# Keys transposed in the input, gates as rows, low weights on GpSimd, and one queue's transfers in a new order

**Profile.** How to read it: one execution, slowest core, us unless ns; L and a number is a source line. 1 busy time by engine, 2 the same in 40 slices (tenths; PEclk the granted TensorE clock), 3 DMA queues, 4 the chain that set the end, 5 groups by cost and what they waited for, 6 DMA issues and landing times.

```text
span 252.5 us, 4801 instructions
## 1 busy us (share of the span) xinstructions
PE 186.5 (74%) x1473; PEld 145.5 (58%) x1473; DVE 158.1 (63%) x445; ACT 121.8 (48%) x333; POOL 130.6 (52%) x155
## 2 busy tenths in 40 slices
PE   1999558642677586799798989988799999997100
PEld 0778546431455263687657767866578888885000
DVE  2787055481667899969785989888154555544024
ACT  2251592742566966778357553512255655553000
POOL 6798920371724727893775617723014444444354
PEclk9997555555555557999859997999999999999755
DMA  6949994999999502044001000112344433210095
GB/s 188 355 135 353 408 445 125 328 228 364 262 329 302 146 4 80 25 150 166 3 21 63 4 0 3 64 39 69 89 123 125 126 108 102 70 55 30 9 291 201
DMA packets 26601, 37.78 MB, mean 150 GB/s; under 512 B 2764, under 2 KB 19920, under 8 KB 26448
## 3 DMA queue, kind: packets, MB, share of 16 engines
q1 hardware_dynamic: 15584, 24.16, 28.8%
q10 hardware_dynamic: 9120, 9.10, 13.2%
q0 software_dynamic: 1872, 4.22, 4.8%
HBM read 23.55 MB, written 14.83 MB: 152 GB/s over the span
## 4 chain that ended last, share of the span: by engine, by line
PE 48%; DVE 20%; ACT 9%; issue 9%; DMA 7%; POOL 4%; SPq 1%; ACTq 0%; DVEq 0%; POOLq 0%
PE pM L1251 8%; PE pQ L1229 8%; PE pU L1188 8%; PE pD L1202 5%; PE pQ L1106 5%; DVE Z L785 5%; ACT Z L543 5%; PE pO L1122 3%; DVE ex L728 3%; PE pT L1211 2%; DMA Z<-ys 2%; DMA x_sb<-x 2%; PE pT L1064 1%; DVE wmax L707 1%; DMA xs<-xrow,slot 1%
## 5 line engine op out<-in xcount | busy, mean ns | idle before, releaser
L460 POOL DMA_INDIRECT ys<-w_ex,kT x23 | 22.6, 983 | 40.9 <-DVE w_ex L965 40.9
L543 ACT ACTIVATE Z<-Z,a_tm 128x128 f32<-128x128 f32 x128 | 40.1, 388 | 7.5 <-POOL Z L425 7.5
L1188 PE MATMUL pU<-x2T,up 128*128 128x256 f16 x264 | 39.5, 309 | 4.6 <-DVE w_up L936 4.6
L432 POOL TENSOR_TENSOR hst<-hst,half 128x16 f32<-128x16 f32 x8 | 24.2, 3027 | 35.7 <-DVE hst L804 35.7
L1188 PEld LDWEIGHTS pU<-x2T,up 128*128 128x128 f16 x264 | 28.0, 110 | 13.5 <-DVE w_up L936 5.4
L785 DVE SCALAR_TENSOR_TENSOR Z<-pQ,Z 128x512 f32<-128x512 f32 x32 | 20.6, 686 | 15.3 <-ACT Z L543 10.8
L1106 PE MATMUL pQ<-qk,kT 32*128 32x128 f32 x256 | 27.4, 375 | 3.6 <-DVE Z L785 3.6
L1106 PEld LDWEIGHTS pQ<-qk,kT 32*128 32x128 f32 x256 | 23.3, 268 | 8.1 <-DVE Z L785 4.3
L1122 PE MATMUL pO<-Z,va 128*32 128x128 f32 x256 | 14.7, 367 | 16.9 <-DVE Z L785 16.9
L965 DVE TENSOR_SCALAR w_ex<-pM,kT 128x256 f32<-128x256 f32 x23 | 11.1, 484 | 24.0 <-PE pM L1251 24.0
L1202 PE MATMUL pD<-w_dn,w_up 128*128 128x256 f32 (+1 forms) x96 | 25.6, 392 | 0.0
(11 more groups left out here) (174 smaller groups left out, 356.8 us busy)
## 6 DMA issues: line engine op xcount, KB each, us to landing
xs<-pad ACTq DMA_DIRECT2D x5, 1677.0 KB, 16.5
Z<-m_rows SPq DMA_DIRECT2D x16, 512.0 KB, 4.9
kT<-xs SPq DMA_DIRECT2D x23, 129.0 KB, 2.1
w_ex<-up_ex SPq DMA_DIRECT2D x4, 704.0 KB, 12.0
wd_ex<-down_ex SPq DMA_DIRECT2D x1, 2048.0 KB, 18.2
Z<-ys SPq DMA_DIRECT2D x8, 256.0 KB, 4.8
x_sb<-x SPq DMA_DIRECT2D x8, 128.0 KB, 4.6
w_up<-up SPq DMA_DIRECT2D x2, 512.0 KB, 6.0
```

Of the source, the lines that this page charges most:

```text
L432: link(pool.tensor_tensor(hst[:, r, 4, :], hst[:, r, 3, :], half[:, :], ALU.pow))
L460: pool.indirect_dma_start(out=ys[:, :], out_offset=bass.IndirectOffsetOnAxis(ap=to, axis=0), in_=y_ex[:, j % YR, :], in_offset=None, bound ...
L543: last = act.activation(Z[:, n % ZB, i, :], Z[:, n % ZB, i, :], ACT.Exp, bias=a_tm[:, h:h + 1], scale=-1.0)
L1188: last = pe.matmul(pU[n % 2][:, w * TOK:(w + 1) * TOK], up16[:, c, a, w, kk, :], x2T[:, g % 2, part_x, kk, :], start=(kk == 0 and i == 0), ...
```

**Starting point.**

- Time, median of 3: 254.48 us (254.14 to 254.59)
- Profiled execution, its own time: 254.78 us
- Its span: 252.5 us
- TensorE busy: 186.5 us (74%)
- VectorE busy: 158.1 us (63%)
- GpSimd busy: 130.6 us (52%)
- ScalarE busy: 121.8 us (48%)
- Moved by DMA: 37.78 MB

**Reference program.**

```python
xn, v = layernorm(x), ctx                       # q = xn, k = v = ctx
ig, fg = [q,k,v] @ Wi + bi, [q,k,v] @ Wf + bf   # 16 gates each per token
F      = cumsum(log_sigmoid(fg))
log_D  = F[t] - F[s] + ig[s]  for s <= t;  M = max over s;  D = exp(log_D - M)
C      = (q @ k.T / 4) * D
h      = (C / max(|sum C|, exp(-M))) @ v
x1     = x + ln_scale * normalized(h per head)
x2     = layernorm(x1)
top2   = two largest of softmax(x2 @ gate_w.T)
y      = sum over top2 of p * proj_e(silu(fc1_e x2) * fc2_e x2)
out    = x1 + y + sigmoid(x2 @ shared_gate_w.T) * shared_expert(x2)
```

**Patch.** The keys come transposed as an input of their own, so TensorE transposes the queries only. The gates come out as rows, 32 rows per sequence (16 of them used), and running sums and maxima are taken along the rows by VectorE; there are three sets of sequences in place of two. The low part of the experts' weights goes from VectorE to GpSimd, with one more ScalarE pass that scales the whole weights; of the shared expert's weights it stays on VectorE. The tokens' weights in the table rows move from VectorE to GpSimd. The padding goes from ScalarE's queue to SyncE's, in ten pieces, and SyncE's other transfers are cut and ordered by a list SP_AT. The first two sequences take their inverse root by two ScalarE functions in place of GpSimd's power. All lists of ticks are new; the new ones have finer ticks.

```diff
-FILLS = 5
+FILLS = 10
...
-SETS = [(0, 2), (2, 8)]
+SETS = [(0, 2), (2, 6), (6, 8)]
+ROWS = 32
+EARLY = 2
...
+SP_AT = dict(fill=[52, 105, 118, 127, 145, 183, 204, 214, 223, 238], up=[61, 68, 115, 142], mrow=[67, 114, 174],
+             ex=[73, 160, 253, 267], Z=[81, 87, 93, 99, 136, 154, 168, 192, 198, 232, 247, 261, 281, 298, 321, 331],
+             dn=[175], dx=[275, 287, 292, 304], xg=[607, 610, 613, 616, 619, 622, 625, 628, 631, 634, 637, 640, 666,
+             676, 685, 695, 704, 714, 723, 732, 742, 751, 761], yt=[873, 876, 879, 882, 885, 888, 891, 894])
...
+                sp.dma_start(k_sb[:, b], keys[b]).then_inc(in_k[b], 16)
+            for b in range(SETS[1][0], B):
                 sp.dma_start(ctx_sb[:, b, :], ctx_in[b]).then_inc(in_c[b], 16)
-            for i in range(PIECES):
-                c0, c1 = piece(i)
-                sp.dma_start(w_up[:, c0:c1], up[c0:c1].rearrange("c p w k f -> p c w k f")).then_inc(in_up[0][i], 16)
...
+            def maxima_out(s):
+
+                b0, b1 = SETS[s]
+                sp.wait_ge(M_ok, s + 1)
+                sp.dma_start(m_rows[b0 * ROWS:b1 * ROWS], Mrow[0:rows_of(s), s, :]).then_inc(m_out[s], 16)
...
-                    b0, b1 = SETS[s]
-                    sp.wait_ge(M_ok, s + 1)
-                    sp.dma_start(m_rows[b0 * NH:b1 * NH], Mrow[0:(b1 - b0) * NH, s, :]).then_inc(m_out[s], 16)
                     sp.wait_ge(m_out[s], 16)
...
-            for n in range(UNITS * SETS[0][1]):
-                maxima_in(n)
-            sp.dma_start(w_dn[:, :, :], down).then_inc(in_dn, 16)
-            for i in range(PIECES):
+            def shared_weights(i):
+
+                c0, c1 = piece(i)
+                sp.dma_start(w_up[:, c0:c1], up[c0:c1].rearrange("c p w k f -> p c w k f")).then_inc(in_up[0][i], 16)
+
+            def expert_weights(i):
+
                 sp.dma_start(w_ex[:, i // 2, i % 2, :], up_ex[i]).then_inc(in_up[1][i], 16)
-            sp.dma_start(wd_ex[:, :, :, :], down_ex).then_inc(in_dx, 16)
-            for n in range(UNITS * SETS[1][0], NU):
-                maxima_in(n)
+
+            def expert_down_weights(i):
+
+                lo, hi = NEX * i // PIECES, NEX * (i + 1) // PIECES
+                sp.dma_start(wd_ex[:, lo:hi], down_ex[:, lo:hi]).then_inc(in_dx, 16)
+
+            def fill(i):
+
+                lo, hi = FILL * i // FILLS, FILL * (i + 1) // FILLS
+                if i == 0:
+                    sp.wait_ge(pool_const, 6)
+                sp.dma_start(xs[lo * P:hi * P].rearrange("(i p) c -> p i c", p=P),
+                             pad[:, :].unsqueeze(1).to_broadcast([P, hi - lo, XW])).then_inc(filled, 16)
+
+            for t in range(END):
+                for s in due(t, SP_AT["mrow"]):
+                    maxima_out(s)
+                for n in due(t, SP_AT["Z"]):
+                    maxima_in(n)
+                for i in due(t, SP_AT["up"]):
+                    shared_weights(i)
+                if t in SP_AT["dn"]:
+                    sp.dma_start(w_dn[:, :, :], down).then_inc(in_dn, 16)
+                for i in due(t, SP_AT["ex"]):
+                    expert_weights(i)
+                for i in due(t, SP_AT["dx"]):
+                    expert_down_weights(i)
+                for i in due(t, SP_AT["fill"]):
+                    fill(i)
...
-                pool.wait_ge(qk_in, b + 1)
+                pool.wait_ge(in_k[b], 16)
                 pool.tensor_tensor(kT[:, b].rearrange("p e c s -> p e (c s)"),
-                                   qk[:, b, 2:4].rearrange("p c s -> p (c s)").unsqueeze(1).to_broadcast([P, 2, E]),
+                                   k_sb[:, b].rearrange("p c s -> p (c s)").unsqueeze(1).to_broadcast([P, 2, E]),
...
+            def low_weights(k):
+
+                _, whole, parts = weights_of(NC_SH + k)
+                pool.wait_ge(whi_ok, NC_SH + k + 1)
+                pool.tensor_tensor(parts[1], whole, parts[0], ALU.subtract).then_inc(elo_ok, 1)
+
+            def row_weights(g):
+
+                r = g % 2
+                b0, q0 = GB * g, 2 * r
+                top, mine, whole = (place[:, r, i] for i in range(1, 4))
+                pool.wait_ge(slot_ok, g + 1)
+                if g >= 2:
+                    pool.wait_ge(xs_in[g - 2], 2 * GB * 16)
+                pool.tensor_copy(xrow[:, q0:q0 + GB, :, E].bitcast(I32), tok[:, b0:b0 + GB, :])
+                link(pool.tensor_tensor(mine, top, whole, ALU.mult))
+                link(pool.tensor_tensor(top, whole, mine, ALU.subtract))
+                for c, part in ((0, top), (1, mine)):
+                    last = pool.tensor_tensor(part[:, :, 0:4], part[:, :, 0:4], part[:, :, 4:8], ALU.add)
+                link(last)
+                for c, part in ((0, top), (1, mine)):
+                    last = pool.tensor_tensor(part[:, :, 0:2], part[:, :, 0:2], part[:, :, 2:4], ALU.add)
+                link(last)
+                for c, part in ((0, top), (1, mine)):
+                    last = pool.tensor_tensor(xrow[:, q0:q0 + GB, c, E + 1], part[:, :, 0], part[:, :, 1], ALU.add)
+                last.then_inc(weight_ok, 1)
...
-                pool.wait_ge(hvar_ok, b + 1)
-                link(pool.tensor_tensor(hst[:, r, 4, :], hst[:, r, 3, :], half[:, :], ALU.pow))
...
-                pool.wait_ge(slot_ok, g + 1)
+                pool.wait_ge(weight_ok, g + 1)
...
             def forget_logs(s):
 
-                act.wait_ge(gif_ok, s + 1)
-                n = set_cols(s)
-                link(act.activation(glog[:, 0, n], gif[:, 1, n], ACT.Abs))
-                link(act.activation(glog[:, 1, n], glog[:, 0, n], ACT.Exp, scale=-1.0))
-                act.activation(glog[:, 2, n], glog[:, 1, n], ACT.Ln, bias=1.0).then_inc(glog_ok, 1)
+                n = rows_of(s)
+                row = gate_row[0:n, s, 0, :]
+                act.wait_ge(T_full, T_AT["gates", s])
+                act.wait_ge(in_wg, 32)
+                act.activation(row, pT[0:n, S:2 * S], ACT.Abs, bias=bias_sb[0:n, 1:2]).then_inc(abs_ok, 1)
+                act.wait_ge(abs_ok, s + 1)
+                link(act.activation(row, row, ACT.Exp, scale=-1.0))
+                act.activation(row, row, ACT.Ln, bias=1.0).then_inc(glog_ok, 1)
 
             def gate_columns(s):
                 act.wait_ge(M_full, M_AT["gate_cols", s])
-                n = set_cols(s)
-                act.activation(eM[:, n], pM[:, 0:n.stop - n.start], ACT.Exp).then_inc(eM_ok, 1)
...
+            def scales(b):
+
+                r = b % 2
+                act.wait_ge(hvar_ok, b + 1)
+                link(act.activation(hst[:, r, 4, :], hst[:, r, 3, :], ACT.Ln))
+                act.activation(hst[:, r, 4, :], hst[:, r, 4, :], ACT.Exp, scale=-0.5).then_inc(scale_ok, 1)
...
-                act.activation(parts[0], whole, ACT.Copy, scale=wmul[:, p:p + 1]).then_inc(whi_ok, 1)
-
-            def fill(i):
-
-                lo, hi = FILL * i // FILLS, FILL * (i + 1) // FILLS
-                act.wait_ge(pool_const, 6)
-                act.dma_start(xs[lo * P:hi * P].rearrange("(i p) c -> p i c", p=P),
-                              pad[:, :].unsqueeze(1).to_broadcast([P, hi - lo, XW])).then_inc(filled, 16)
...
+                last = act.activation(parts[0], whole, ACT.Copy, scale=wmul[:, p:p + 1])
+                if p:
+                    last = act.activation(whole, whole, ACT.Copy, scale=wmul[:, p:p + 1])
+                last.then_inc(whi_ok, 1)
...
+            def gate_rows(s):
+
+                n = rows_of(s)
+                log, least, total, a = (gate_row[0:n, s, i, :] for i in range(4))
+                dve.wait_ge(abs_ok, s + 1)
+                link(dve.tensor_scalar(least, pT[0:n, S:2 * S], bias_sb[0:n, 1:2], 0.0, ALU.add, ALU.min))
                 dve.wait_ge(glog_ok, s + 1)
+                link(dve.tensor_tensor(least, least, log, ALU.subtract))
+                link(dve.tensor_tensor_scan(total, ones[0:n, :], least, 0.0, ALU.mult, ALU.add))
+                dve.scalar_tensor_tensor(out=a, in0=pT[0:n, 0:S], scalar=bias_sb[0:n, 0:1], in1=total,
+                                         op0=ALU.add, op1=ALU.subtract).then_inc(a_ok, 1)
+                dve.wait_ge(a_ok, s + 1)
+                dve.tensor_tensor_scan(Mrow[0:n, s, :], ones[0:n, :], a, -3e38, ALU.mult, ALU.max).then_inc(M_ok, 1)
                 dve.wait_ge(M_ok, s + 1)
+                dve.scalar_tensor_tensor(out=nFM[0:n, s, :], in0=total, scalar=-1.0, in1=Mrow[0:n, s, :],
+                                         op0=ALU.mult, op1=ALU.subtract).then_inc(nFM_ok, 1)
...
-            def qk_columns(b):
-
-                pe.wait_ge(in_c[b], 16)
+            def q_columns(b):
+
                 if b >= 2:
                     pe.wait_ge(qk_in, b - 1)
-                for c in range(2):
-                    pe.transpose(qk_bank(b)[:, (2 + c) * S:(3 + c) * S], ctx_sb[:, b, c * P:(c + 1) * P], id32)
                 pe.wait_ge(xn_ok, b + 1)
                 for c in range(2):
```

(122 more changed lines are left out.)

158 lines of the change are left out of this document (88 added, 70 removed).

**Outcome.** New time over old: 0.967, so faster.

The changed kernel takes 245.76 us (median of four runs, 245.6 to 246.3) beside 254.31 us for the kernel before on the same chip: a ratio of 0.967, 95% interval 0.965 to 0.969. That is 8.6 us less (254.31 - 245.76); some 20 us had been forecast.

What follows compares the result with a forecast made beforehand. TensorE nearly fills the time from 155 us; earlier, in attention and shared expert, no engine is full, though DMA may become the limit of the first 75 us. 254.5 - 24 + 4 = about 234 us, range 220 to 248.

Steps and rivals of the forecast that it cites:

- First term: ScalarE's queue, attention stretch: ScalarE stands 4.24 and 4.50 us issuing padding into a full queue; moving it away saves 8.7 us.
- Second term: VectorE's chain: the low parts of the experts' weights leave it, an estimated 7 us saved for the eight.
- Third term: TensorE, early: key transposes and turning gates into rows go, and gaps close with looser order; estimated 8 us saved.
- The 4 us forecast as given back: On the chain: ScalarE's scaling of whole expert weights, GpSimd's low parts and longer row weights cost an estimated 4 us.
- The feared way to the other side: SyncE's queue: each padding piece ahead of a Z load delays a unit 3 us; about 264 us, chance of slower 0.10.

**Why the direction was right and the size wrong.**

**The main cause of the gain** is that the padding no longer holds attention up, as it did in five large pieces on ScalarE's queue. With the padding put back in that form, near its old times, and all else of the change kept, the kernel took 255.4 us; the changed kernel takes 245.8 and the kernel before 254.3. How it held attention up is read from the trace of that run: one issue of padding lasted 12.80 us, ScalarE idled 12.01 us behind it, and exponentials whose input was ready 4.7 us earlier than in the changed kernel began 6.4 us later. The delay passed down to the end: attention ended 9.5 us later, the first expert tile began 9.3 us later, the kernel ended 9.6 us later. Time in padding issues on ScalarE beside the time of the kernel:

| kernel | ScalarE in padding issues, us | time, us |
|---|---|---|
| after (padding on SyncE) | 0 | 245.8 |
| after, ten pieces on ScalarE, spread | 3.9 | 247.9 |
| after, five large pieces on ScalarE, spread | 2.0 | 247.8 to 256.2 (median 254.2) |
| before | 13.0 | 254.3 |
| after, five large pieces on ScalarE, close together | 14.9 | 255.4 |
| before, ten small pieces alone | 34.2 | 268.4 |

In five of the six the two go together. The row of five large pieces, spread, does not fit: no issue stalled there, yet the profiled run of 254.6 us began its expert tiles as late as with a stall, after GpSimd had waited 13.20 us for one load of maxima rows (7.37 us in the changed kernel). So a stalled issue is one way, seen in the traces, in which the padding cost time. That it is the only one is not shown, and how the 9.6 us divide between stalled issues and late loads stays open.

The queue's owner alone is worth about 2 us, and the size of a piece does not decide whether its issue stalls (1677 KB pieces were issued in 0.4 us each when spread). What goes with the stall is the padding that the same queue has not yet moved. Counted from the packets in the traces (1032 bytes each), every issue of up to 0.53 us met at most 1664 unfinished padding packets of ScalarE's queue, and every issue of 1.74 us and more met 2141 to 3328. Small pieces issued close together in the old order of the weight transfers stalled too, and made that kernel slower by 13 us; the part of the order and that of the closeness are not separated.

**First term, 8.7 us for the padding: near in size, its reason only half right.** The two idle pieces of 4.24 and 4.50 us on the chain were a fair price; putting the five pieces back cost 9.6. But the reason given, that the work leaves ScalarE's queue, is worth about 2 us of it: ten smaller, spread pieces left on that queue took 247.9 us. And the 9.6 may hold late loads beside the stall. That the two numbers lie so close is in part luck.

The Trainium skill, "DMA: Bandwidth & Descriptors", section "Issuing engines are not separate DMA queues", says that transfers run on the same 16 DMA engines whoever issues them, and that spreading them over issuers saves only the issue time, "which is usually small relative to the DMA itself". The trace agrees for an issue that does not stall (0.38 to 0.41 us), not for one that does: 6.77, 12.80 and 14.71 us here, of an engine that had exponentials to compute.

**Second term, 7 us for the low parts of the experts' weights: this step failed.** It took eight operations off VectorE's part of the chain and did not ask what they do to VectorE when they run on GpSimd. With these low parts put back on VectorE the kernel took 245.77 us, the same as with them on GpSimd (245.76). VectorE lost eight operations, 9.2 us before, but an operation of two columns, 0.17 us long, then took 3.40 us and ended only as the last of three back-to-back GpSimd subtractions did; the four of its kind cost 5.7 us after 0.7. That step lies on the routing that leads to the table rows, and so to the expert tiles. With the subtractions left out the sum took 0.16 us again and the kernel 239.9 us, so 5.9 us of what the move could have given were taken back. The 4 us forecast as given back did name GpSimd's low parts, but as work on GpSimd's own way to the last table rows; that they would hold VectorE was put at nothing.

**Third term, 8 us for key transposes, gates as rows and closing gaps: this step failed too.** VectorE's first scores product started 0.8 us earlier (31.58 to 30.81 us). Gaps did close: attention ended 36 us earlier. But work that had filled them had to follow, and the expert tiles began only 9.5 us earlier. With the padding put back as five large pieces, and ScalarE's standing in it so brought to about the size of before (14.9 us beside 13.0), all the rest of the change came to a ratio of 1.005 (1.000 to 1.009), so to no gain. As far as the runs can be added up: 9.6 for the padding, 0 for the low parts, and about -1 left over for the rest (8.6 - 9.6), in place of 8.7 + 7 + 8 - 4.

**What was not the limit by itself.** After the change, three lighter kernels gained nothing: 17.3 us less of GpSimd's power (246.7 us), 88 TensorE products fewer (247.0, at a lower granted clock, 0.88 in place of 0.94 ahead of the expert tiles), 8.3 us less of VectorE's feature products (246.6). The power stood on the chain of waits with three pieces of about 3 us between 109 and 125 us, and its absence still did not show in the time. In all three the long standing of VectorE remained (5.1, 3.4 and 4.6 us for one operation). Whether two of them together would gain was not tried.

**The feared way to the other side** was that padding pieces in SyncE's queue would each delay a load of maxima rows by 3 us, a third of 17.33 us halved. That price was misread: the 17.33 us of three loads are mostly SyncE's wait for TensorE to free a buffer, and one issue took 0.36 to 0.47 us before and after. What did come is that the loads land later, 7.4 us after their issue in place of 4.9 (medians), and that GpSimd stood 20.8 us in six waits for them, before in none. The time did not rise by it.

**What to carry to other kernels.**

Look at how long a DMA issue lasts on an engine that computes. Where it is much more than the 0.4 us of most issues here, the engine's own work waits, and in these runs earlier transfers of the same queue had not drained. Issue them farther apart, in smaller pieces, or from an engine that computes nothing; cutting them up without spreading them made the kernel before slower. A row that merges several issues also holds the waits between them, so read the duration of one. Before moving an operation from VectorE to GpSimd, ask which short VectorE operations will fall into its time: here 9.2 us moved was worth nothing. And a lead in one stage (36 us) is not a gain at the end (8.6 us) when the work that filled the gaps must still be done, nor is a piece on the chain of waits always worth its length.

**What the runs showed of the hardware that was not expected.**

- A VectorE operation of 0.17 us took 3.40 us beside three GpSimd subtractions of 1.5 us each, 135.69 to 140.16 us; it ended with the last of them. Two other VectorE operations ran beside the first of them in 0.41 and 0.49 us. When the subtractions were gone, the longest took 0.18 us. In another run 5.10 us fell on an operation of 0.18 us.

The Trainium skill, "SBUF — State Buffer", section "SBUF: two separate sides", calls the port pair that VectorE and GpSimd share an exclusive lock: the one that starts first, GpSimd or a VectorE operation of certain kinds, keeps it for the whole instruction, and the other fully blocks. The trace agrees that an operation is held, but one instruction of 1.5 us does not account for 3.40 us: here it lasted over the instructions that followed too. That the lock is what held it, no run here shows.

- A padding issue took 0.38 or 14.71 us on ScalarE, and the size of the piece did not decide it: the 14.71 us were of a small one, a large one took 0.41. At the start of the long one 2560 padding packets of the same queue were unfinished, and at no issue of up to 0.53 us were there more than 1664.
- GpSimd's power on 128x16 elements takes 2.96 us, more than its subtraction of 128x704 (1.54 us). Its group in the kernel after (busy us, mean ns, then idle):

```profile
L505 POOL TENSOR_TENSOR hst<-hst,half 128x16 f32<-128x16 f32 x6 | 17.8, 2963 | 1.2 <-DVE hst L883 1.1
```
